# A second pair of q/k buffers, an earlier drain of the normalisations, and a barrier made into a gate

### What is the reference?

```python
x = L0_attn_x                       # (8, 2048, 1024) f32, one (2048, 1024) per core
xn = _layernorm(x, axis=-1)
x = x + _L0_attn_ref(xn, w_in, b_in, w_out, b_out) + _L0_ffn_ref(xn, w_gate, w_up, w_down)
...
# _L0_attn_ref: 16 heads of 64, causal, ALiBi
qkv = x @ w_in + b_in
scores = einsum('bhqd,bhkd->bhqk', q, k) / sqrt(64) + alibi_bias
attn = softmax(scores, axis=-1)
out = einsum('bhqk,bhkd->bhqd', attn, v) @ w_out + b_out
...
# _L0_ffn_ref: HIDDEN 1024, INNER 4096, ternary weights, activations rounded per token
gate = silu(_bitlinear(x, w_gate))
up = _bitlinear(x, w_up)
return _bitlinear(gate * up, w_down)
```

### What was edited?

Attention gets two q buffers and two k buffers, used by turns; they take the place where the probability tiles `p_sb` were, and `p_sb` gets space of its own. The wait of TensorE on the last scores before the next pair's projection is gone, and ScalarE waits for the scores of two pairs ago instead. The wait for the layernorm's last transfers moves to the start of attention, since `p_sb` now lies where they read and wrote. In the last block of attention (`hp == 7 and qh == 1`) a pending normalisation is emitted at every key step as long as there is one. Before the down projection the barrier in front of the load of `s_md` is replaced by a gate on the last gate/up matmul and on the stores of `s_md`; the barrier behind it stays.

```diff
-        q_fm = ba.alloc_at(wv_region, 2048)
-        k_fm = ba.alloc_at(wv_region + 2048, 2048)
-        p_sb = [[ba.alloc_at(wv_region + 4096 + 512 * (3 * l + i), 512) for i in range(3)] for l in range(2)]
+        q_fm2 = [ba.alloc_at(wv_region, 2048), ba.alloc_at(wv_region + 4096, 2048)]
+        k_fm2 = [ba.alloc_at(wv_region + 2048, 2048), ba.alloc_at(wv_region + 6144, 2048)]
+        p_sb = [[ba.alloc(512) for i in range(3)] for l in range(2)]
...
         B.waitg("tensor", tv)
+        B.waitg("scalar", B.ln_final)
+        B.waitg("vector", B.ln_final)
+        B.ln_final = None
         wq_cast_next = load_wqk(0)
+        qk_guard2 = [[], []]
         for hp in range(8):
             par = hp % 2
+            q_fm, k_fm = q_fm2[par], k_fm2[par]
             wq_cast = wq_cast_next
             B.waitg("tensor", [wq_cast[-1]])
-            B.waitg("tensor", qk_guard)
...
                     B.waitg("scalar", [tg])
+                    B.waitg("scalar", qk_guard2[par])
+                    qk_guard2[par] = []
...
-                    if B.ln_final is not None:
-                        B.waitg("scalar", B.ln_final)
-                        B.waitg("vector", B.ln_final)
-                        B.ln_final = None
...
+                final_blk = (hp == 7 and qh == 1)
                 for si, (j, ki) in enumerate(keys):
                     sp = si % 3
-                    if len(norm_pending) > 3:
+                    if len(norm_pending) > (0 if final_blk else 3):
                         emit_norm(1)
...
             wqk_guard[par] = list(qk_guard[-1:])
+            qk_guard2[par] = list(qk_guard[-1:])
+            qk_guard = []
...
+        B.gateup_tail = [tg]
         ba.reset(); fa.reset()
         B.ba.reset()
...
-        B.barrier()
         B.dma("sync", md_all.rearrange("p (c t) -> p c t", c=NO),
-              B.s_md.rearrange("t (c p) -> t c p", c=NO), "DTR", transpose=True)
+              B.s_md.rearrange("t (c p) -> t c p", c=NO), "DTR", transpose=True,
+              gate=B.gateup_tail + B.mdone.get("d", []))
         B.op("vector", lambda e: e.tensor_scalar(out=B.ddq_all[:], in0=B.dq2_all[:], scalar1=B.mav["d"], scalar2=None, op0=ALU.mult))
         B.barrier()
```

More of the change, by code:

```diff
@@ L561, in ph_attention @@
                         B.waitg("tensor", B.bguard[sbank])
-                        tg = B.op("tensor", lambda e, b=Sb, l=loc, k=ki, a=wlo, z=whi: e.matmul(
+                        tg = B.op("tensor", lambda e, b=Sb, l=loc, k=ki, a=wlo, z=whi, kf=k_fm, qf=q_fm: e.matmul(
                             b[0:128, 0:z - a],
-                            k_fm[64 * l:64 * l + 64, 128 * k:128 * k + 128],
-                            q_fm[64 * l:64 * l + 64, a:z],
+                            kf[64 * l:64 * l + 64, 128 * k:128 * k + 128],
+                            qf[64 * l:64 * l + 64, a:z],
                             start=True, stop=True, tile_position=(64 * l, 0)))
```

### Where does the old version spend its time?

One profiled execution on the slowest core, in us unless ns is written; L12 is line 12 of the kernel. 1 busy time (PEld: TensorE's weight loads), 2 busy tenths in 40 slices (PEclk: granted clock), 3 DMA queues, 4 the chain that ended last, 5 costly groups with the idle time before them and its releaser, 6 DMA issues.

```text
span 2345.0 us, 23284 instructions; the slowest of 8 cores (2302.7 to 2345.0 us)
## 1 busy us (share of the span) xinstructions
PE 1473.4 (63%) x5304; PEld 529.9 (23%) x5304; DVE 1016.8 (43%) x1703; ACT 754.8 (32%) x1182; POOL 164.4 (7%) x276
## 2 busy tenths in 40 slices
PE   0003444465756576756657632949999999419998
PEld 0001111121212121211212100314444444104443
DVE  3016667455467763347674320205555555401110
ACT  0762222456544457665445620011111121000000
POOL 2000111000011110001110000100000000000000
PEclk9996767655656675656657665979999999759999
DMA  5764556232334543435451039780000000395651
GB/s 149 247 215 135 175 179 181 93 104 96 104 91 139 152 141 103 128 96 140 136 150 39 15 76 190 233 162 36 37 37 36 37 37 36 75 199 137 149 141 54
DMA packets 277097, 274.29 MB, mean 117 GB/s; under 512 B 208226, under 2 KB 224738, under 8 KB 276964
## 3 DMA queue, kind: packets, MB, share of 16 engines
q1 hardware_dynamic: 256740, 205.68, 34.6%
q0 software_dynamic: 20224, 67.12, 7.5%
HBM read 155.32 MB, written 67.11 MB: 95 GB/s over the span
## 4 chain that ended last, share of the span: by engine, by line
PE 44%; DVE 23%; DMA 12%; ACT 8%; issue 8%; SPq 2%; DVEq 1%; POOL 0%; ACTq 0%; POOLq 0%
PE pb L895 9%; PE pb L816 9%; PE pb L794 8%; DVE fa L522 7%; ACT ba L575 5%; PE pb L442 5%; PE pb L492 3%; PE pb L645 3%; DMA fa<-w_gate 3%; DVE ba L755 3%; DVE ba L715 2%; DVE ba L717 2%; PE pb L562 2%; SPq L188 2%; DVE ba L720 2%
## 5 line engine op out<-in xcount | busy, mean ns | idle before, releaser
L575 ACT ACTIVATE ba<-pb,fa 128x512 bf16<-128x512 f32 (+2 forms) x554 | 338.2, 610 | 254.3 <-PE pb L562 206.8
L492 PE MATMUL pb<-ba 128*65 128x512 bf16 x502 | 258.0, 549 | 163.2 <-DVE ba L589 127.0
L895 PE MATMUL pb<-ba 128*128 128x512 bf16 x992 | 227.3, 389 | 85.7 <-DMA ba<-s_n 85.7
L744 PE MATMUL pb<-ba 128*128 128x512 bf16 x256 | 89.6, 513 | 299.9 <-DVE ba L358 171.1
L816 PE MATMUL pb<-ba 128*128 128x512 bf16 x896 | 221.0, 388 | 25.1 <-DMA ba<-s_mu 25.1
L562 PE MATMUL pb<-ba 64*128 64x512 bf16 (+2 forms) x502 | 129.6, 489 | 161.0 <-DVE ba L537 159.9
L522 DVE RECIPROCAL fa<-fa 1x512 f32<-1x512 f32 x64 | 213.9, 3342 | 31.2 <-ACT fa L517 26.4
L794 PE MATMUL pb<-ba 128*128 128x512 bf16 x896 | 223.3, 391 | 5.5 <-issue 5.5
L804 ACT ACTIVATE fa<-pb,fa 128x512 f32<-128x512 f32 x128 | 88.1, 688 | 379.0 <-PE pb L798 372.6
L826 DVE SCALAR_TENSOR_TENSOR fa<-pb,fa 128x512 f32<-128x512 f32 x128 | 96.1, 751 | 173.8 <-PE pb L820 173.7
L895 PEld LDWEIGHTS pb<-ba 128*128 128x128 bf16 x992 | 98.8, 100 | 209.0 <-issue 109.5
(11 more groups left out here) (101 smaller groups left out, 1295.0 us busy)
## 6 DMA issues: line engine op xcount, KB each, us to landing
fa<-w_gate SPq DMA_DIRECT2D x64, 512.0 KB, 5.1
fa<-w_up SPq DMA_DIRECT2D x64, 512.0 KB, 3.9
fa<-w_down SPq DMA_DIRECT2D x64, 512.0 KB, 4.1
fa<-x SPq DMA_DIRECT2D x48, 512.0 KB, 5.7
s_n<-ba POOLq DMA_DIRECT2D x32, 512.0 KB, 2.9
fa<-w_in SPq DMA_DIRECT2D x24, 512.0 KB, 6.0
s_mg<-ba POOLq DMA_DIRECT2D x32, 256.0 KB, 5.3
s_mu<-ba POOLq DMA_DIRECT2D x32, 256.0 KB, 4.4
```

Source lines behind the costliest of these rows:

```text
L492: g = B.op("tensor", lambda e, ob=B.P[obank], k=ki2, hh=h2, pb=pbuf2, f1=first, l1=lastk: e.matmul(ob[0:65, :], v_sb[:, 1040 * k + 65 * hh ...
L575: eg.append(B.op("scalar", lambda e, b=Sb, q=qg0, g0=gw, a=wlo, c=col, pb=pbuf, jj=j: e.activation(out=pb[:, q - 512 * jj:q - 512 * jj + g ...
L744: B.em("tensor", lambda e, b=Pb, cc=c, t=ts_, hh=half: e.matmul(b[:], xn_fm[cc][:, 128 * t:128 * t + 128], wv_sb[:, 1024 * cc + 512 * hh:1 ...
L895: B.em("tensor", lambda e, b=Pb, cc=c, lt=tl, hh=half, nf=n2f: e.matmul(b[:], nf[cc][:, 128 * lt:128 * lt + 128], md[cc][:, 512 * hh:512 * ...
```

### How fast was the old version?

| quantity | value |
|---|---|
| time, median of 2 runs | 2322.95 us (2322.37 to 2323.52) |
| the profiled execution | 2346.5 us |
| its span, slowest core | 2345.0 us (cores: 2302.7 to 2345.0 us) |
| TensorE matmul busy | 1473.4 us (63%) |
| VectorE busy | 1016.8 us (43%) |
| ScalarE busy | 754.8 us (32%) |
| mean granted TensorE clock, core 0 | 0.764 |

### What did the forecast say?

The prediction took a wait at the end of a stage as the limit in both places. From 2323 us it took 18 us for the turn and 0 for attention: 2305 us, 8 times in 10 between 2293 and 2317.

### Faster or slower?

Change in run time: -0.66%.

With the change the kernel takes 2310.96 us (median of 30 runs) against 2326.34 us (median of 29 runs of the kernel before). The ratio is 0.9934 with a 95% interval of 0.9916 to 0.9953: 15.4 us, or 0.7%, faster. The medians are over all executions; the ratio leaves out those that a lower granted clock on one die held back clearly.

A forecast was written before the change was run, and what follows sets the result against it.

The forecast's parts named there:

- within 2%: Whole kernel: the time changes by no more than 2% either way, chance 0.92.
- the likeliest case: Whole kernel: 2305 us, with 18 us gained at the turn to the down projection and 0 in attention.
- The sum: Whole kernel: 2323 - 18 + 0 = 2305 us, from the turn to the down projection and attention.
- the worst case: Last attention block: six early normalisations cost 32 us against 17 + 5 gained, 2333 us; slower by over 2%: 0.03.
- The load would start right behind the last matmul: Turn to the down projection: load of s_md starts about 1 us behind the last gate/up matmul, removing 19 us.
- The two stores would lengthen the load: Turn to the down projection: stores share the DMA engines with the load of s_md, costing up to 4 us.
- Rounding and stores would take 20 us beside the load: Turn to the down projection: they need 20 us and finish long before the 41.12 us load of s_md.
- The second pair of q/k buffers would bring nothing: Attention projections: no gain, since TensorE stood idle only once, 14.9 us for a weight cast, never for scores.
- The early drain in the last block: End of attention: saves some 5 us of 20 us, given back by reciprocal waits; net 0, give or take 5.
- about six normalisations were to be drained early: Last attention block: each makes TensorE wait for a 3.34 us reciprocal that may be just begun, costing 5 us together.
- The strongest way to slower: Last attention block: six full reciprocal waits plus 2 us broadcasts, 32 us, give 2333 us; slower by over 2%: 0.03.

### Why was the prediction right?

The forecast was 2305 us, between 2293 and 2317, and within 2%. Measured were 2311 us, a ratio of 0.9934, so both held, and the time lies 6 us above the likeliest case. About 3 of the 6 are the level of the runs: the forecast started from 2323 us, and the kernel before measured 2326 us in the runs that the comparison rests on. The gain was forecast as 18 us and measured as 15.4. The sum was not quite its own working: that gave 15 to 19 us for the turn, whose middle is 17, and the sum for the worst case used 17; with 18 only 1 us was left for what the stores cost the load, and they cost 4.6 us.

The main cause. The gain comes from replacing the barrier ahead of the 8 MB transposing load of `s_md` by a gate on the last gate/up matmul and the stores of `s_md`. With that edit alone the kernel took 2310.4 us, ratio 0.9947 (0.9917 to 0.9977), and the stretch from the last gate/up matmul to the first down matmul fell from 83.6 to 66.4 us; with all edits but that one it took 2328.7 us, ratio 1.0004, and nothing was gained.

Step by step:

- The load would start right behind the last matmul, 19 us earlier. Right: as a mean over the eight cores it starts 0.2 us behind it after and 20.0 us behind it before, so 19.8 us earlier.
- The two stores would lengthen the load by up to 4 us by sharing the DMA engines. Right in kind and slightly low. With the stores beside it the load took 44.2, 43.5 and 44.0 us in the three kernels that have the gate and these stores (means over eight cores); in the three where no store runs beside it, it took 39.8, 38.6 and 39.4 us. That is 4.6 us more. When the last tile was not stored, the tile before was stored twice and all else was left, the load fell from 44.2 to 39.4 us and the turn, from the last gate/up matmul to the first down matmul, from 67.6 to 62.7 us. From 19.8 us less 4.6 us comes 15.2 us, and the turn lost 15.7 us as a mean over the cores, 16.0 as a median. On the sharing the Trainium skill says, on its page "DMA: Bandwidth & Descriptors", section "Issuing engines are not separate DMA queues", that transfers issued by different engines end up on the same 16 DMA engines and interleave there. The trace agrees: over the eight cores GpSimd's stores went from 2.9 to 4.6 us each to 9.0 to 14.5 us each beside SyncE's load.
- Rounding and stores would take 20 us beside the load and be done long before it. Right in the consequence, wrong in size: slowed by the load, they took 35 us on core 7 (from 2006 to 2041 us), since VectorE had to wait 13.6 us for the one staging buffer before it could write the second half. Of a load of 48 us that left 13 us to spare.
- The second pair of q/k buffers would bring nothing, since TensorE had never waited for the scores before a projection. Right: the eight pairs take 844.4 us from the first to the last projection matmul with the buffers and 844.5 us without. Only the gate was needed for the gain.
- The early drain in the last block would save 5 us at the end and give 5 us back in the block. Right in sign on both sides, too small in both: the end of attention fell from 24.8 to 17.8 us, and the stretch from the last projection matmul to the last product with V rose from 98.9 to 107.8 us. The balance is +2 us instead of 0. That it came out so near is partly luck: both terms were too small, by 2 and by 4 us, and the errors cancel in part. With the threshold of pending normalisations put back and all else as changed, the two stretches were again 24.9 and 99.0 us.
- In that step about six normalisations were to be drained early, each at the price of a wait for its reciprocal. Five were left for the end before, and two after, so three more are in the block: in its last half TensorE has five broadcasts where it had two. Each takes 1.93 us, 5.8 us of the 9 in all. The rest is waiting on balance. A normalisation that has stood in the queue three deep has its reciprocal done when TensorE comes to it, and one drained at once has not, for which TensorE waits 5.6 us in the middle of the block, and 1.7 us more for an exponential ahead of the first early broadcast. Against that its waits for the multiply fell, from 18.4 to 15.8 us on core 7 and from 19.3 to 16.0 us on core 0. For the likeliest case the prediction had looked at the waits for reciprocals alone and left out the broadcasts.
- The strongest way to slower, six full stalls of 5.3 us for 2333 us, didn't come: the block lost 9 us, not 32. The three normalisations that are pending at the start of its last half already have their reciprocals, and only one wait for a reciprocal, of 5.6 us, stands in the block.

What stays open: whether the 2 us of the drain can be seen in the time at all. The stages show them, since attention takes 970.0, 970.7 and 971.6 us in three kernels with the drain and 968.2, 967.6 and 968.4 us in three without it, while the times of the kernels with and without the drain differ by less than their intervals. The stages together also give a little less than the times: 15.7 us from the turn less 2 us for the drain is about 14 us, and 15.4 us were measured, well within an interval of 11 to 20 us.

### What carries over to other kernels?

A barrier ahead of a long load makes the load wait for everything that happens to be unfinished; ask what the load reads and overwrites, and gate it on that. It is safe only if unfinished work neither writes what the load reads nor touches what it overwrites. The gain is the time from the last true dependency to the end of the barrier, less what the displaced transfers take from the load they now run beside. Draining deferred work earlier shortens the tail, here by 7 us, and moves that work into the busy stretch, here for 9 us; count there the work itself as well as the stalls for inputs that are not ready.

### What did the runs show of the hardware?

Two stores of 512 KB took 2.9 to 4.8 us each by themselves (two kernels, eight cores each) and 8.3 to 14.5 us each beside a transposing load of 8.39 MB (three kernels), while that load lost only 4.6 us. An estimate from the bytes says much the same: the load moves 8.39 MB in 39.3 us without company (the mean of three kernels), 213 GB/s, and 1.05 MB at that rate are 4.9 us. So the pair cost the load about its own bytes, and a short transfer beside a long one suffered far more in proportion than the long one did.

The Trainium skill gives 261 GB/s for a DMA transpose with a non-contiguous middle dimension, on the page "DMA: Bandwidth & Descriptors", section "Latency and other measured facts". This load reached 213 GB/s with eight cores loading at once, and the measurement decides here; no run shows what makes the difference, or how fast one core would load by itself.
